# v multiplied by the channel weights as it is turned, and q's norms applied by GpSimd, in a fused attention and feed-forward block

### What is the reference?

```python
qkv = conv3x3_depthwise(W_qkv @ ln(x) + b)          # inside each 8 x 8 window, 64 windows a side
q, k, v = split(qkv)                                # 6 heads of 16 channels, 64 pixels a window
q = q * hd ** -0.5
q = q / clip(norm(q, over pixels), 1e-12);  k = k / clip(norm(k, over pixels), 1e-12)
attn_ch = softmax(einsum('bhcn,bhdn->bhcd', q, k) * temperature)
attn_sp = softmax(einsum('bhcn,bhcm->bhnm', q, k) + bias)
out = einsum('bhcd,bhdn->bhcn', attn_ch, v)
out = einsum('bhcn,bhnm->bhcm', out, attn_sp)
x = x + proj_w @ out + proj_b
h = relu(W1 @ q8(ln(x)) + b1)                       # operands rounded to fp8 e5m2, sums to fp16
x = x + (W2 @ q8(h) + b2)                           # hidden size 384
```

### What does the change do?

The channel weights are applied to v ahead of the spatial product, in the matmuls that turn v to pixels (`mix_v`: 24 products of a 32x64 piece of v, held as weights, with 32 columns of the transposed channel weights). These replace `turn_v` and `weigh_channels`; `vn` is then computed from three banks of `wide_ps` in place of one of `turn_ps`. With that, `u_sb` is projected directly, in one matmul call; `att_sb`, its two evacuations and the second copy of the projection weights are gone. VectorE computes the channel weights one slot earlier. The multiplication of q by its reciprocal norms goes from VectorE to GpSimd, after its first layer norm. The order of the pieces within a slot changes: the projection and the turning of x1 come earlier, the hidden layer comes behind three taps of the convolution, the statistics of x1 stand ahead of the hidden bias on VectorE. The short lists of the last slots are changed in the same sense.

```diff
         z_sp = sb("z_sp", [128, PAIRS, NW // 2, 2])
-        rz_sp = sb("rz_sp", [128, NW // 2, PAIRS, 2])
-        vn = sb("vn", [128, NW // 2, C])
+        rz_sp = sb("rz_sp", [128, PAIRS, NW // 2, 2])
+        vn = sb("vn", [128, PAIRS, NW // 2, PC])
         g_ch = sb("g_ch", [C, NW, PC])
...
                 after(sp, "kv", n)
-                after(sp, "vps", n - 2)
+                after(sp, "mvps", n - 2)
                 side = n % 2
...
                 nc.scalar.activation(e_ch[:, :, :], gs_ch[:, :, :], ACT.Exp).then_inc(done["e_ch"], 1)
-            def attended(m):
-                after(act, "attps", m)
-                for half, bank in enumerate((conv_ps[2], turn_ps[:, 1, :])):
-                    nc.scalar.activation(att_sb[:, half * PX // 2:(half + 1) * PX // 2], bank[0:C, 0:PX // 2], ACT.Copy)\
-                      .then_inc(done["att_sb"], 1)
...
                     square(c, 0, "qsq", "qss")
-                if live(m):
-                    attended(m)
-                if live(s):
+                if live(s):
+                    channel_exp(s)
                     spatial_exps(s)
-                    channel_exp(s)
                 if live(n):
                     turned_qk(n)
+                if live(m):
+                    attended_pixels(m)
                 if live(g):
                     hidden_sums(g)
-                if live(m):
-                    attended_pixels(m)
                 if b == 1:
...
                     after(dve, "qktb", u)
+                    after(dve, "qn", u - 1)
                     nc.vector.scalar_tensor_tensor(qk_r[:, :, :], qk_tb[:, :, :], 1.5, qk_y[:, :, :],
                                                    ALU.add, ALU.mult).then_inc(done["qkr"], 1)
-            def unit_norm(n, j, dst, src, name):
-                nc.vector.tensor_tensor(per_window(dst), per_window(src[0:C, n % 2, :]),
-                                        qk_r[:, j, :].unsqueeze(2).to_broadcast([C, NW, NP]),
-                                        ALU.mult).then_inc(done[name], 1)
...
-            def norm_q(n):
-                after(dve, "sp", n - 2, PAIRS)
-                after(dve, "tq", n - 2)
-                after(dve, "qkr", n)
-                unit_norm(n, 0, qn[:, n % 2, :], qv_sb, "qn")
             def norm_k(n):
                 after(dve, "tk", n - 1)
                 parted(dve, n - 1)
-                unit_norm(n, 1, kn[:, :], kv_sb, "kn")
+                after(dve, "qkr", n)
+                nc.vector.tensor_tensor(per_window(kn[:, :]), per_window(kv_sb[0:C, n % 2, :]),
+                                        qk_r[:, 1, :].unsqueeze(2).to_broadcast([C, NW, NP]),
+                                        ALU.mult).then_inc(done["kn"], 1)
...
                 after(dve, "rz_sp", s)
-                after(dve, "vps", s)
+                after(dve, "mvps", s)
+                after(dve, "ups", s - 1)
                 nc.vector.tensor_tensor(
-                    vn[:, :, :].rearrange("p w (h d) -> p (w h) d", d=HD),
-                    turn_ps[:, 0, 0:NQ * C].rearrange("p (h d) -> p h d", d=HD),
-                    rz_sp[:, :, :, :].rearrange("p w r a -> p (w r a)").unsqueeze(2)
-                    .to_broadcast([128, NW // 2 * HEADS, HD]), ALU.mult).then_inc(done["vn"], 1)
+                    vn[:, :, :, :].rearrange("p r w (a d) -> p r (w a) d", d=HD),
+                    wide_ps[:, :, 0:NW // 2 * PC].rearrange("p r (h d) -> p r h d", d=HD),
+                    rz_sp[:, :, :, :].rearrange("p r w a -> p r (w a)").unsqueeze(3)
+                    .to_broadcast([128, PAIRS, NW, HD]), ALU.mult).then_inc(done["vn"], 1)
...
                     clamp_squares(n)
-                if live(m):
-                    channel_weights(m)
-                    turn_weights(m)
                 if live(n):
...
                     channel_max(s)
-                if live(n):
-                    norm_q(n)
                 if live(s):
                     shift_scores(s)
                 if live(n):
                     norm_k(n)
                 if live(a):
                     lower_input(a)
+                if live(m):
+                    add_input(m)
                 if live(b):
                     dve.wait_ge(s_xp[b % XB], 16 * (b // XB + 1))
                     statistics(1, b, lambda j: xp[:, b % XB, j, :])
                 if live(c):
                     sum_squares(c, 0, "qsq", "qss")
-                if live(m):
-                    add_input(m)
                 if live(s):
                     channel_sums(s)
                     channel_inverse(s)
+                    channel_weights(s)
+                    turn_weights(s)
                 setup_between(b, s)
+                if live(m):
+                    statistics_2(m)
                 if live(g):
                     hidden_bias(g)
-                if live(m):
-                    statistics_2(m)
                 if b > 0 and (live(b) or live(m)):
...
+            def norm_q(n):
+                after(pool, "sp", n - 2, PAIRS)
+                after(pool, "tq", n - 2)
+                after(pool, "qkr", n)
+                nc.gpsimd.tensor_tensor(per_window(qn[:, n % 2, :]), per_window(qv_sb[0:C, n % 2, :]),
+                                        qk_r[:, 0, :].unsqueeze(2).to_broadcast([C, NW, NP]),
+                                        ALU.mult).then_inc(done["qn"], 1)
             def add_residual(g):
...
                     normalise(a)
+                if live(n):
+                    norm_q(n)
                 if live(f):
                     add_residual(f)
                 if live(s):
                     position_bias(s)
             for t in LAST_SLOTS:
                 n, s, m, g, f = last_units(t)
+                if live(n):
+                    norm_q(n)
                 if live(g - 1):
...
+            def mix_v(m):
+                after(pe, "aT_ch", m)
+                gathered(pe, m)
+                after(pe, "f16", m - 3)
+                after_latest(pe, ("h16", m - 2), ("p_sp", m, PAIRS))
+                for i in range(NW // 2):
+                    for h in range(2):
+                        w = 2 * i + h
+                        for r in range(PAIRS):
+                            ch = slice(r * PC, (r + 1) * PC)
+                            last = mm(wide_ps[h * NP:(h + 1) * NP, r, i * PC:(i + 1) * PC],
+                                      v_sb[ch, m % 2, w * NP:(w + 1) * NP], aT_ch[ch, m % 2, h * NW // 2 + i, :],
+                                      start=True, stop=True)
+                last.then_inc(done["mvps"], 1)
             def weigh_v(m):
                 after(pe, "vn", m)
-                after_latest(pe, ("h16", m - 2), ("p_sp", m, PAIRS))
                 for w in range(NW // 2):
                     for r in range(PAIRS):
                         for h in range(2):
                             px = slice(h * NP, (h + 1) * NP)
                             last = mm(wide_ps[r * PC:(r + 1) * PC, h, w * 2 * NP:(w + 1) * 2 * NP],
-                                      vn[px, w, r * PC:(r + 1) * PC],
+                                      vn[px, r, w, :],
                                       p_sp[px, m % 2, r, w, :, :].rearrange("p a n -> p (a n)"),
...
                 scores(s)
-            def weigh_channels(m):
-                after(pe, "u1", m)
-                after(pe, "aT_ch", m)
-                after(pe, "g_ch", m + 1)
-                if live(m + 3):
-                    after(pe, "v2", m + 3)
-                    after(pe, "x2q", m - 1)
-                else:
-                    after(pe, "xs2", m - 1)
-                for pair in range(NW // 2):
-                    for r in range(PAIRS):
-                        ch = slice(r * PC, (r + 1) * PC)
-                        for half in range(2):
-                            i, to = half * (NW // 2) + pair, (r + half) % PAIRS
-                            bank = turn_ps[:, 1, :] if half else conv_ps[2]
-                            last = mm(bank[to * PC:(to + 1) * PC, pair * NP:(pair + 1) * NP], aT_ch[ch, m % 2, i, :],
-                                      u_sb[ch, i * NP:(i + 1) * NP], start=True, stop=True)
-                last.then_inc(done["attps"], 1)
...
-                after(pe, "att_sb", m, 2)
-                for half, rows_in in enumerate((projT, proj_nextT)):
-                    last = mm(by_half(conv_ps[2][0:C, :])[:, :, half, :], rows_in,
-                              att_sb[:, half * PX // 2:(half + 1) * PX // 2].rearrange("p (i n) -> p i n", n=NP),
-                              start=True, stop=True)
-                last.then_inc(done["yps"], 1)
+                after(pe, "u1", m)
+                if live(m + 3):
+                    after(pe, "v2", m + 3)
+                    after(pe, "x2q", m - 1)
+                else:
+                    after(pe, "xs2", m - 1)
+                mm(conv_ps[2][0:C, :].rearrange("p (i h n) -> p i h n", h=2, n=NP), projT,
```

(59 more changed lines are left out.)

### What did one profiled run look like?

How to read it: one execution, slowest core, us unless ns; L and a number is a source line. 1 busy time by engine, 2 the same in 40 slices (tenths; PEclk the granted TensorE clock), 3 DMA queues, 4 the chain that set the end, 5 groups by cost and what they waited for, 6 DMA issues and landing times.

```text
span 1204.6 us, 59471 instructions; the slowest of 8 cores (1195.2 to 1204.6 us)
## 1 busy us (share of the span) xinstructions
PE 1107.6 (92%) x22534; PEld 728.7 (60%) x22534; DVE 919.8 (76%) x3020; ACT 897.1 (74%) x1808; POOL 423.8 (35%) x521
## 2 busy tenths in 40 slices
PE   1899999999999999999999999999999999999654
PEld 0566666666666666666666666666666666666431
DVE  5378887888788877887887777888788878887551
ACT  1358878887888787878888868887888788878544
POOL 2133433333333333333434333343334333433311
PEclk9999999999999999999999989999999999999755
DMA  5132233223322332233223223222322332222100
GB/s 147 43 84 50 74 72 75 57 73 74 76 55 73 74 76 55 73 75 74 54 74 76 67 53 78 67 60 73 76 60 69 73 76 58 72 61 62 37 22 20
DMA packets 127163, 80.39 MB, mean 67 GB/s; under 512 B 87265, under 2 KB 110017, under 8 KB 126785
## 3 DMA queue, kind: packets, MB, share of 16 engines
q1 hardware_dynamic: 125746, 75.63, 26.2%
q10 hardware_dynamic: 1136, 0.96, 0.3%
HBM read 27.29 MB, written 12.58 MB: 33 GB/s over the span
## 4 chain that ended last, share of the span: by engine, by line
PE 83%; ACT 6%; issue 5%; SPq 2%; DVE 2%; DMA 2%; POOL 0%; ACTq 0%; POOLq 0%; DVEq 0%
PE conv_ps L1037 17%; PE conv_ps L1038 17%; PE wide_ps L1083 6%; PE conv_ps L1040 6%; PE conv_ps L1061 6%; PE wide_ps L1097 5%; PE turn_ps L1068 5%; PE wide_ps L1163 4%; ACT p_sp L412 4%; PE wide_ps L1192 3%; PE turn_ps L1111 3%; PE conv_ps L1138 3%; PE conv_ps L1074 2%; PE conv_ps L1068 2%; PE conv_ps L1152 2%
## 5 line engine op out<-in xcount | busy, mean ns | idle before, releaser
L1037 PE MATMUL conv_ps<-xa,conv_a 128*128 128x448 f16 (+2 forms) x1152 | 399.1, 346 | 1.9 <-DVE xb L639 1.4
L1038 PE MATMUL conv_ps<-xb,conv_b 128*128 128x448 f16 (+2 forms) x1152 | 397.9, 345 | 0.0
L980 POOL TENSOR_TENSOR p_sp<-p_sp,rel_exp 128x512 f32<-128x512 f32 x192 | 238.8, 1270 | 235.9 <-ACT p_sp L412 235.9
L969 POOL TENSOR_SCALAR xn<-xp,ln_r,ln_nb 128x96 f32<-128x96 f32 x256 | 107.6, 435 | 348.8 <-DVE ln_nb L633 348.8
L1037 PEld LDWEIGHTS conv_ps<-xa,conv_a 128*128 128x128 f16 x1152 | 112.3, 97 | 94.5 <-issue 3.2
L1038 PEld LDWEIGHTS conv_ps<-xb,conv_b 128*128 128x128 f16 x1152 | 112.9, 98 | 86.9 <-issue 1.8
L989 POOL TENSOR_TENSOR o_sb<-x,fb 96x512 f32<-96x512 f32 x64 | 73.9, 1155 | 192.2 <-DVE fb L859 192.2
L371 ACT ACTIVATE xn<-x_pix,ln_nb,ln_r 128x96 fp8e5<-128x96 f32 x256 | 98.5, 455 | 43.8 <-DVE ln_nb L633 43.8
L471 ACT ACTIVATE hq<-hb 128x1536 fp8e5<-128x1536 f16 x64 | 94.9, 1483 | 37.1 <-DVE hb L812 37.1
L818 DVE TENSOR_REDUCE z_sp<-p_sp 128x24 f32<-128x1536 f32 x64 | 112.2, 1753 | 3.7 <-POOL p_sp L980 2.5
L412 ACT ACTIVATE p_sp<-wide_ps 128x512 f32<-128x512 f32 x192 | 100.9, 598 | 10.1 <-PE wide_ps L1083 6.5
(11 more groups left out here) (116 smaller groups left out, 2338.1 us busy)
## 6 DMA issues: line engine op xcount, KB each, us to landing
xp<-x_pix SPq DMA_DIRECT2D x64, 192.0 KB, 3.6
kx<-kn SPq DMA_DIRECT2D x384, 32.0 KB, 2.0
xc<-x_chan SPq DMA_DIRECT2D x64, 192.0 KB, 3.0
out<-o_sb SPq DMA_DIRECT2D x64, 192.0 KB, 2.6
v_sb<-qv_sb SPq DMA_DIRECT2D x64, 64.0 KB, 2.6
v_sb<-v_sb SPq DMA_DIRECT2D x256, 16.0 KB, 2.2
v_sb<-kv_sb SPq DMA_DIRECT2D x64, 64.0 KB, 2.8
xr<-xa SPq DMA_DIRECT2D x128, 28.0 KB, 1.9
```

The costliest lines, as they stand in the source:

```text
L969: nc.gpsimd.tensor_scalar(xn[0][:, j, :], xp[:, u % XB, j, :], ln_r[:, 0, j:j + 1], ln_nb[:, 0, j:j + 1], ALU.mult, ALU.add).then_inc(done ...
L980: nc.gpsimd.tensor_tensor(weights, weights, table.unsqueeze(1).to_broadcast([128, NW // 2, 2 * NP]), ALU.mult).then_inc(done["pb"], 1)
L1037: mm(dst, conv_a[:, dy + 1, cols(dx)], shifted(xa), start=(k == 0), stop=False)
L1038: mm(dst, conv_b[:, dy + 1, cols(dx)], shifted(xb), start=False, stop=False)
```

### How long did it take before?

| | |
|---|---|
| median of 3 runs | 1205.47 us (1203.65 to 1206.45) |
| profiled execution, span | 1204.6 us (slowest core, number 3; the cores lie between 1195.2 and 1204.6 us) |
| busy over the span | PE 1107.6 us, DVE 919.8 us, ACT 897.1 us, POOL 423.8 us |
| PE instructions | 22534 matmuls |
| 100 to 617.3 us | PE busy 505.15 of 517.3 us, 10550 matmuls, granted clock 1.00 |
| 1100 to 1150 us | PE busy 38.08 of 50 us, granted clock 0.82 |
| 1150 to 1205 us | PE busy 26.37 of 55 us, granted clock 0.50 |
| DVE `qn` 96x512 f32 | 43.5 us, 64 of 679 ns |
| ACT `att_sb` 96x256, two a unit | 23.9 and 24.3 us, 64 of 374 and 64 of 379 ns |
| POOL sum of 96x512 f32 | 73.9 us, 64 of 1155 ns |

### Faster or slower?

Run time went up by 2.3%.

The kernel after takes 1232.2 us (1230.42 to 1232.98, 4 runs) against 1204.56 us before; the ratio is 1.0228, with a 95% interval of 1.021 to 1.0246. It is 2.3% slower; 1178 us, 2.2% faster, had been forecast. Executions in which the cores of one die ran at a lower granted clock and took longer are left out everywhere, which leaves the second experiment with two times and no interval.

The account below looks back on a forecast made before the run. TensorE was taken to bound the steady part. From 1205.5 us, 34 saved by fewer matmuls, 12 given back by stalls at the output layer and 5 saved in the last slots made 1178 us (1164 to 1198).

Parts of the forecast that it names:

- TensorE bounds the steady part, so matmuls taken out are time taken out, 0.56 us per unit, 34 us: TensorE, some 60 steady units: turning v and weighing channels go, 24 small products come; net 0.56 us less each, 34 us.
- The output layer stands 0 to 0.5 us for the divided v, 0.2 at the likeliest, 12 us in all: TensorE, steady units: the output layer overwrites a bank the division reads, so it stalls 0.2 us each, 12 us given back.
- VectorE's and ScalarE's savings are not worth anything, GpSimd's q is free: Per unit VectorE loses 0.68 us, ScalarE 0.75, neither bounding; GpSimd gets about 1.2 us for q, needed only later.
- The last slots gain 5 us from the shorter way of u: Last 115 us: u goes straight to the projection; products and two 0.38 us evacuations leave five units, roughly 5 us.
- The way to the other side: v late by 0.9 us and all behind it held up, 1221 us: VectorE's division comes 0.9 us late per unit, delaying the output layer and all behind: about 1221 us; slower given 0.09.

Follow-up runs that it names:

- the second experiment: The kernel after with the multiplication of q by its reciprocal norms moved back from GpSimd to VectorE at its old place; 1232.37 and 1235.33 us.

### Why was the prediction wrong?

The main cause: TensorE must now hold the output layer until VectorE has divided v, and the divided v comes 1.02 us too late in each unit, 60.4 us in all, more than the change saves. Two things together make it so late: VectorE's product of the channel weights now falls into GpSimd's position products and takes 1176 ns in place of 438, and TensorE has too little other work ahead of the output layer. With GpSimd's products cut to 16 of 512 columns, most of the position bias left out, the kernel took 1197.4 us; with two more taps of the convolution ahead of the output layer 1196.5 us; with both 1177.2 us, TensorE then waiting 2.8 us. The kernel before took 1204.6 us, the kernel after 1232.2.

- *TensorE bounds the steady part, so matmuls taken out are time taken out, 0.56 us per unit, 34 us.* The size was about right. A steady unit took 17.32 us before. After, it took 17.63 us with 1.02 us of waiting, 16.61 without; in the run with short products and moved taps 16.87 us with 0.05 of waiting, 0.50 under 17.32 once that is taken off. The condition behind it, that nothing else becomes late, is what failed.
- *The output layer stands 0 to 0.5 us for the divided v, 0.2 at the likeliest, 12 us in all.* This is the step that failed: 1.02 us, 60.4 us in all. The place was right and the size was short by a factor of five. The forecast moved blocks of work against one another (the hidden layer 1.3 us later, the statistics ahead of it) at the lengths that they had before. It did not ask what GpSimd is doing at VectorE's new places, although the trace of the kernel before answers that: in the last two units the same product ran while GpSimd was in its position products, and took 1172 and 719 ns instead of 422. In the kernel after it cost 0.74 us more in each unit, and it was pinned. In nearly every steady unit it ended 2.77 to 2.83 us after GpSimd's first position product began, and so it did with q's norms back on VectorE, with the weighing of v ahead of the output layer and with the two taps moved; the few that ended at 1.55 or 4.00 us also ended about 0.3 us after one of the products. The forecast also let the output layer start the moment v was divided; between the two lay 0.25 to 0.38 us. With GpSimd's products cut, TensorE still waited 28.4 us, 0.49 in each of 58 units: that is the top of the forecast range, and what the new order costs even without the meeting.
- *VectorE's and ScalarE's savings are not worth anything, GpSimd's q is free.* Right for q, in the kernel after as it stands: with q's norms back on VectorE it took 1232.4 and 1235.3 us against 1232.2, so that half of the change hardly helped and did not hurt. What ScalarE's saving is worth was not tried.
- *The last slots gain 5 us from the shorter way of u.* Wrong in sign: they lost 5.7 us. The new products that turn v write the banks in which the hidden layer lies, so in the short slots they wait for its evacuation, and the division of v waits for them. The timeline of the kernel after, last slots:

```profile
1163.79 1.75 DVE L797 TENSOR_REDUCE z_sp<-p_sp 128x24 f32<-128x1536 f32 x1 [5.25 <-POOL p_sp L953]
...
1169.61 1.10 PE L1086 MATMUL wide_ps<-aT_ch,v_sb 32*64 32x32 f32 x48 [2.07 <-ACT h L449]
...
1170.92 0.56 DVE L823 TENSOR_TENSOR vn<-wide_ps,rz_sp 128x384 f32<-128x384 f32 x1 [4.19 <-PE wide_ps L1086]
```

  Before, the division started 0.17 us after its reciprocal:

```profile
1169.31 0.56 DVE L843 TENSOR_TENSOR vn<-turn_ps,rz_sp 128x384 f32<-128x384 f32 x1 [0.17 <-DVE rz_sp L831]
```

  That these 4.19 us are what makes the end longer was read from the trace and not tried by itself, so the cause stays open. With GpSimd's products cut to 16 columns the end took 55.7 us (54.7 before, 60.35 after) although the same wait was there. That doesn't decide it: the products stand on the same way (the sum over them waits 5.25 us for GpSimd, and VectorE adds the input only behind that sum), and the kernel before, which has them in full, was not run without them.
- *The way to the other side: v late by 0.9 us and all behind it held up, 1221 us.* That is what happened, with 1.02 in place of 0.9 and a tail that lost, though the way there did not name what would make v late. It had been priced at 9 in 100; before the change the divided v was ready 0.2 us after the moment at which the output layer started, a margin that was already negative and should have made it far likelier.

An explanation formed after the result fell too. The chain of waits that ended last in the kernel after is VectorE's for 43% of the span and TensorE's for 14%, which suggests that VectorE's work sets the slot. Yet 0.68 us more of it in each unit, q's norms, changed next to nothing, and two taps moved on TensorE won 35.7 us. The chain follows semaphores, and a block between VectorE and GpSimd leaves none.

Left open: how the 1.02 us divide between the block, the quarter of a microsecond and the changed order. Cutting GpSimd's products took 0.53 us of them away, but with the meeting it took 208 us of GpSimd's busy time away (503.6 to 295.4). Moving the channel weights early and holding GpSimd back for them, with all work kept, gave 1218.5 us, 13.7 less; there the product was back at 422 ns, but GpSimd's products came later and the next instruction collided (the hidden bias, 433 for 340 ns). If the earlier place gains nothing by itself, these two runs put the share of the meeting between 13.7 and 34.8 us.

### What carries over to other kernels?

Before an instruction of VectorE is moved, lay GpSimd's timeline beside its new place; an instruction with two SBUF inputs may have to sit out the rest of what GpSimd runs. The last, short slots of a kernel can show such a meeting before its steady part does. When a product moves to banks that another stage shares, the next writer of those banks inherits its lateness: give TensorE independent work ahead of that writer, and compare finish and start times at that place, handoff included, before counting the saved matmuls. And where an instruction's mean grows with the same shape and no wait is shown, look for who else runs; adding or removing work ahead of it tells whether its end is pinned.

### What was not expected of the hardware?

- The block shows as length, not as idle time: 1176 ns for 438, up to 1549 ns, with no releaser in the profile. It works both ways: GpSimd's third product, hit by the waiting instruction, was recorded at 1.45 us for the 1.27 of the others, and its products took 249.9 us for 238.8 before; with the channel weights moved out of their way they took 238.5 us again.
- float16 `tensor_scalar` with one tensor input met it as well: the hidden bias took up to 897 ns for 340 when it came while GpSimd was in its third product. The kernel before had a little of this: there the bias began at 601.07, 0.29 us before GpSimd's third product ended, and its mean was 370 ns. The Trainium skill, page "SBUF — State Buffer", section "Who interferes with whom", counts `tensor_scalar` among the instructions that can enter a mode with two ports and then contend; the run agrees. The reductions of VectorE kept their length in every kernel (`z_sp` 1740 to 1753 ns).
